# Relative logits shifted by predicated copies instead of masked products and a sum

## The edit

The one-hot table becomes a table of two bits per partition and axis, `turn`. The shift is made in two halves on VectorE. Within PSUM, the logits are overwritten by those two places on, where the bit of two is set (7 of 9 are written); the first 6 are copied to `brel`; and `brel` is overwritten by the logits one place on, where the bit of one is set. `brel` now has two buffers and holds a step's result in that step. GpSimd's products and VectorE's copy and sum are gone.

```diff
-        shift = sb("shift", 2 * QS, F32)
+        turn = sb("turn", 4, U32)
...
-                        if on(n - 1, GT):
-
-                            dve.wait_ge(sem["prod_done"], n)
-                            dve.tensor_reduce(brel[:], view(prod, 0, 128, 0, [[QS, 2 * PAIRS * KS], [1, QS]]),
-                                              AX.X, ALU.add).then_inc(sem["b_done"], 1)
                         if on(n - 2, GT):
                             dve.wait_ge(sem["exp_done"], n - 1)
                             dve.tensor_reduce(ssum[:, n8], by_pair(sp_, b0), AX.X, ALU.add
                                               ).then_inc(sem["sum_done"], 1)
                         if on(n, GT):
                             dve.wait_ge(sem["s_mm"], n + 1)
-                            need(dve, sem["prod_done"], n - 1)
-                            dve.tensor_copy(view(rel, 0, 128, b0 * PAIRS * 2 * RN, [[2 * RN, PAIRS], [1, 2 * RN]]),
-                                            view(ps_s[g % 2], 0, 128, KN, [[KR, PAIRS], [1, 2 * RN]])
-                                            ).then_inc(sem["rel_out"], 1)
+                            dve.copy_predicated(rel_at(g, 0, KS + 1), turned_by(0, KS + 1), rel_at(g, 2, KS + 1)
+                                                ).then_inc(sem["by_two"], 1)
                         if on(n - 2, GT):
                             dve.wait_ge(sem["sum_done"], n - 1)
                             need(dve, sem["norm_done"], n - 3)
                             dve.reciprocal(srcp[:, n8], ssum[:, n8]).then_inc(sem["rcp_done"], 1)
+                        if on(n, GT):
+                            dve.wait_ge(sem["by_two"], n + 1)
+                            need(dve, sem["e_done"], n - 1)
+                            dve.tensor_copy(brel_at(b0), rel_at(g, 0, KS)).then_inc(sem["rel_out"], 1)
...
+                        if on(n, GT):
+                            dve.wait_ge(sem["rel_out"], n + 1)
+                            dve.copy_predicated(brel_at(b0), turned_by(1, KS), rel_at(g, 1, KS)
+                                                ).then_inc(sem["b_done"], 1)
...
                             pool.tensor_tensor(view(erel, 0, 128, 0, [[KN, PAIRS], [KS, KS], [1, KS]]),
-                                               view(brel, 0, 128, 0, [[KS, PAIRS], [0, KS], [1, KS]]),
-                                               view(brel, 0, 128, PAIRS * KS, [[KS, PAIRS], [1, KS], [0, KS]]),
+                                               view(brel, 0, 128, b1 * 2 * PAIRS * KS, [[2 * KS, PAIRS], [0, KS], [1, KS]]),
+                                               view(brel, 0, 128, b1 * 2 * PAIRS * KS + KS,
+                                                    [[2 * KS, PAIRS], [1, KS], [0, KS]]),
                                                ALU.add).then_inc(sem["e_done"], 1)
...
-                        if on(n, GT):
-                            pool.wait_ge(sem["rel_out"], n + 1)
-                            need(pool, sem["b_done"], n)
-                            for ax in range(2):
-
-                                last = pool.tensor_tensor(
-                                    view(prod, 0, 128, ax * PAIRS * KS * QS, [[KS * QS, PAIRS], [QS, KS], [1, QS]]),
-                                    view(rel, 0, 128, b0 * PAIRS * 2 * RN + ax * RN, [[2 * RN, PAIRS], [1, KS], [1, QS]]),
-                                    view(shift, 0, 128, ax * QS, [[0, PAIRS], [0, KS], [1, QS]]), ALU.mult)
-                            last.then_inc(sem["prod_done"], 1)
...
-    shift = np.concatenate([(QS - 1 - part[:, None] % QS == np.arange(QS)),
-                            (QS - 1 - (part[:, None] // QS) % QS == np.arange(QS))], axis=1).astype(np.float32)
+    steps = np.stack([QS - 1 - part % QS, QS - 1 - part // QS % QS], axis=1)
+    turn = np.concatenate([steps // 2, steps % 2], axis=1).astype(np.uint32)
```

More of the change, by code:

```diff
@@ L87, in conv_preact_program @@
 def conv_preact_program(nc, x_in, wqkv_in, wout_in, rel_in, wconv_in, bias_in, ident_in, gsum_in,
-                        shift_in, edge_in, own_head_in, x1_dram, out):
+                        turn_in, edge_in, own_head_in, x1_dram, out):
     with ExitStack() as ctx:
@@ L303, in _ @@
                     sp.dma_start(gsum[:], gsum_in).then_inc(w_loaded, 16)
-                    sp.dma_start(shift[:], shift_in).then_inc(w_loaded, 16)
+                    sp.dma_start(turn[:], turn_in).then_inc(w_loaded, 16)
                     sp.dma_start(edge[:], edge_in).then_inc(w_loaded, 16)
@@ L389, in conv_preact_program @@
         with ExitStack() as pb:
-            names = ("zf_done", "zh_done", "zl_done", "q_mm", "k_mm", "kf_done", "qb_done", "s_mm", "rel_out", "prod_done",
+            names = ("zf_done", "zh_done", "zl_done", "q_mm", "k_mm", "kf_done", "qb_done", "s_mm", "rel_out", "by_two",
                      "b_done", "e_done", "s2_done", "max_done", "sub_done", "exp_done", "sum_done", "rcp_done",
@@ L406, in conv_preact_program @@
             NS = PAIRS * KN
-            rel = sb("rel", 2 * PAIRS * 2 * RN, F32, pb)
-            prod = sb("prod", 2 * PAIRS * KS * QS, F32, pb)
-            brel = sb("brel", 2 * PAIRS * KS, F32, pb)
+            brel = sb("brel", 2 * 2 * PAIRS * KS, F32, pb)
             erel = sb("erel", NS, F32, pb)
@@ L654, in _, with rel_at, turned_by, brel_at @@
                 link = [linker(dve, gn_sem[b]["step_done"]) for b in range(B)]
+                def rel_at(g, step, cols):
+                    return view(ps_s[g % 2], 0, 128, KN + step, [[KR, PAIRS], [RN, 2], [1, cols]])
+                def turned_by(bit, cols):
+                    return view(turn, 0, 128, 2 * bit, [[0, PAIRS], [1, 2], [0, cols]])
+                def brel_at(b):
+                    return view(brel, 0, 128, b * 2 * PAIRS * KS, [[2 * KS, PAIRS], [KS, 2], [1, KS]])
                 def body(u, s, slot, on):
@@ L1153 @@
         "groups": groups,
-        "shift": shift,
+        "turn": turn,
         "edge": np.concatenate([first, final], axis=1).astype(np.float32),
```

## What the kernel has to compute

```python
x = x + _L0_conv_ref(_gn(x), ...)
x = x + _L1_conv_ref(_gn(x), ...)

# inside layer 0
def relative_logits_1d(q, rel_k):
    r = (rel_k.shape[0] + 1) // 2
    logits = jnp.einsum('bxyd,rd->bxyr', q, rel_k)
    logits = rel_to_abs(logits.reshape(b * h, w, 2 * r - 1)).reshape(b, h, w, r)
    return jnp.broadcast_to(logits[:, :, None, :, :], (b, h, r, w, r))

attn = jnp.einsum('bnd,bmd->bnm', q, k)
attn = attn + rel_pos_emb(q, rel_height, rel_width) + FIXED_MASK
attn = jax.nn.softmax(attn, axis=-1)
out = jnp.einsum('bnm,bmd->bnd', attn, v)
```

## The kernel as it stood

| | before |
|---|---|
| time, median of 3 runs | 3522.76 us (3522.46 to 3523.82) |
| the profiled execution: time, span | 3521.84 us, 3520.1 us |
| busy in the span: PE / DVE / ACT / POOL | 93% / 94% / 80% / 75% |
| 120 to 1200 us (attention): PE / DVE / ACT / POOL busy | 1041.97 / 1065.22 / 937.74 / 922.56 us of 1080 |
| 1400 to 2300 us (attention): PE / DVE / ACT / POOL busy | 869.89 / 883.59 / 807.59 / 786.51 us of 900 |
| granted TensorE clock, mean of the core | 0.991 |
| L884 POOL products: count, busy, mean | 1024, 502.8 us, 512 ns |

### Profiler output for the unedited kernel

The page is one execution under the profiler, slowest core; times in us unless marked ns, Lnnn a source line. Parts: engine busy times, 40 slices in busy tenths (PEclk is TensorE's granted clock), DMA queues, the critical chain, the costliest instruction groups (busy, mean ns, idle before and its releaser), DMA issues. The chain is left out here.

```text
span 3520.1 us, 135736 instructions
## 1 busy us (share of the span) xinstructions
PE 3280.4 (93%) x55822; PEld 2222.0 (63%) x55822; DVE 3314.1 (94%) x5655; ACT 2810.3 (80%) x4951; POOL 2643.7 (75%) x3839
## 2 busy tenths in 40 slices
PE   0699999999999999899999999999699999999999
PEld 0477777777777777677777777777244444444444
DVE  9799999999999999999999999999799888888887
ACT  0788888888888889799999999998667777777774
POOL 1688888888888878788888888888556665656664
PEclk9999999999999999999999999999799999999999
DMA  9334433443344333233333333332433443434332
GB/s 401 105 108 120 123 117 108 120 123 117 107 121 123 111 87 93 75 93 93 93 93 93 93 93 93 93 92 71 161 135 147 154 156 148 150 150 158 150 147 86
DMA packets 433702, 431.58 MB, mean 123 GB/s; under 512 B 10176, under 2 KB 406336, under 8 KB 414656
## 3 DMA queue, kind: packets, MB, share of 16 engines
q1 hardware_dynamic: 433088, 422.91, 37.3%
HBM read 288.39 MB, written 134.48 MB: 120 GB/s over the span
## 5 line engine op out<-in xcount | busy, mean ns | idle before, releaser
L1117 POOL TENSOR_TENSOR sb_tf<-sb_cf 128x1024 f32<-128x1024 f32 x256 | 610.1, 2384 | 416.0 <-DVE sb_tl L1098 386.7
L595 PEld LDWEIGHTS ps_s<-sb_kf,sb_qb 128*64 128x64 f32 x16384 | 523.5, 138 | 186.0 <-issue 111.0
L726 DVE TENSOR_TENSOR sb_qb<-ps_q,sb_own_head 128x1024 f32<-128x1024 f32 x512 | 621.0, 1213 | 10.5 <-PE ps_q L532 10.1
L1003 PE MATMUL ps_c<-sb_th,sb_wc_h 128*128 128x512 f16 x1536 | 586.2, 382 | 23.6 <-DVE sb_tl L1098 23.6
L595 PE MATMUL ps_s<-sb_kf,sb_qb 128*64 128x54 f32 x16384 | 592.0, 225 | 14.2 <-issue 9.0
L868 POOL TENSOR_TENSOR sb_erel<-sb_brel 128x288 f32<-128x288 f32 x512 | 351.3, 686 | 315.3 <-DVE sb_brel L668 272.9
L1003 PE MATMUL ps_c<-sb_th,sb_wc_l 128*128 128x512 f16 x1536 | 585.3, 381 | 0.0
L1003 PE MATMUL ps_c<-sb_tl,sb_wc_h 128*128 128x512 f16 x1536 | 585.1, 381 | 0.0
L884 POOL TENSOR_TENSOR sb_prod<-sb_rel,sb_shift 128x192 f32<-128x192 f32 x1024 | 502.8, 512 | 1.4 <-DVE sb_rel L677 1.4
L1032 ACT CAST sb_th<-sb_tf 128x1024 f16<-128x1024 f32 x256 | 263.9, 1043 | 274.5 <-POOL sb_tf L1117 273.4
L1098 DVE TENSOR_TENSOR sb_tl<-sb_tf,sb_th 128x1024 f16<-128x1024 f32 x256 | 424.6, 1659 | 17.1 <-ACT sb_th L1032 17.1
(11 more groups left out here) (131 smaller groups left out, 7564.4 us busy)
## 6 DMA issues: line engine op xcount, KB each, us to landing
sb_xc<-x SPq DMA_DIRECT2D x64, 1280.0 KB, 5.4
sb_x<-rows SPq DMA_DIRECT2D x128, 512.0 KB, 4.0
x<-sb_x SPq DMA_DIRECT2D x128, 512.0 KB, 3.8
out<-sb_oc SPq DMA_DIRECT2D x64, 1024.0 KB, 3.9
sb_xb<-rows SPq DMA_DIRECT2D x124, 520.0 KB, 5.9
sb_abuf<-rows SPq DMA_DIRECT2D x16, 2048.0 KB, 12.3
sb_st<-rows SPq DMA_DIRECT2D x64, 512.0 KB, 5.1
sb_xb<-rows SPq DMA_DIRECT2D x4, 780.0 KB, 11.0
```

The costliest lines, as they stand in the source:

```text
L595: last = pe.matmul(s_at, qb[:, qc:qc + QB], kf[:, kc:kc + KR], start=True, stop=True)
L726: dve.tensor_tensor(view(qb, 0, 128, vh * QBW + p * NW * QB, [[QB, NW], [QN, HEADS], [1, QN]]), view(ps_q, 0, 128, 0, [[QN, NW], [0, HEADS ...
L1003: last = pe.matmul(m_at, wt[:, tap], t_at(z), start=(c == 0), stop=(c == 8))
L1117: pool.tensor_tensor(tf[:, k * TF:(k + 1) * TF], view(cf, 0, 128, c0 + ra * W, [[2 * W, PAIRROWS], [1, W]]), view(cf, 0, 128, c0 + rb * W, ...
```

## A guess before measuring

VectorE, busy 98 to 99%, was taken to bound the attention, with TensorE a close second. 512 x 0.13 gave about 65 us, less TensorE's share about 55 us: 3468 us, range 3438 to 3552.

## On the chip

The edit saved 0.8% of the run time.

| | before, same chip | after |
|---|---|---|
| time, median of 6 runs | 3524.15 us (3522.46 to 3525.14) | 3496.28 us (3493.61 to 3496.82) |
| span of the profiled execution | 3520.1 us | 3495.0 us |
| busy PE / DVE / ACT / POOL | 93% / 94% / 80% / 75% | 94% / 93% / 81% / 62% |

The ratio is 0.992 (95% interval 0.9907 to 0.9933): faster by 28 us.

What follows compares the result with a forecast made beforehand.

Steps and rivals of the forecast that it cites:

- a predicated copy costs what a plain copy of its size does: VectorE, attention: if a predicated copy streams one element a cycle, start distance is elements/0.96 + 70 ns.
- The rival, twice the time an element: VectorE: a predicated copy takes two cycles an element, adding 0.217 us a step; about 3556 us; chance of slower 0.28.
- the three operations cost 0.53 us from start to start against 0.68 us for the two old ones: VectorE, each group step: new operations 0.19 + 0.17 + 0.17 us replace reduction 0.46 and copy 0.22 us.
- the term of 0.145 us saved a step: VectorE, attention: three new operations replacing the reduction and the copy of relative logits save 0.145 us a group step.
- each step of the second half saves 0.145 us, and the one without statistics 0.08 us: VectorE, attention: 0.145 us saved a step; 0.08 us in the no-statistics step, where part of the exponential wait stays.
- TensorE's floor takes the rest: TensorE, attention: its shortest group step, 4.26 us, and its couplings take some of about 65 us, leaving about 55.

## Afterwards

### Why the prediction was right in its direction and twice too large

The forecast was 55 us, and 28 us were measured (25.1 us between the spans of the two profiled executions). The attention has two halves: the first also takes the moments of staged rows on VectorE, the second doesn't. The main cause of the 25 us: in the first half, where VectorE is busy for 988 of 1000 us, the new operations are 0.098 us a step cheaper than the old ones (a unit of four steps 18.52 to 18.13 us), which gives about 18 us (20.7 us over 56 units, less 2.8 us lost ahead of the first). In the second half a loop through ScalarE, VectorE and GpSimd sets the pace, and the change shortens it by only 0.10 us a unit (17.71 to 17.61 us), which gives about 7 us.

- **That a predicated copy costs what a plain copy of its size does: right.** The prediction's formula (from the old copy, 144 elements in 297 ns) gives about 264 and 247 ns for 112 and 96 elements; they took 269 and 255 ns. The plain copy beside them took 257 ns for 96. The rival, twice the time an element (217 ns more a step) and a slower kernel, fell with that.
- **That the three operations cost 0.53 us from start to start against 0.68 us for the two old ones: right in themselves** (0.51 against 0.67 us). But the term of 0.145 us saved a step was too large, since the neighbours weren't free. The row update behind the plain copy takes 476 ns, not 433, and its successor starts 0.39 us later, not 0.35. What follows the reciprocal starts after 0.13 us, not 0.11. That leaves 0.10 us, and 0.098 were measured. With the copies moved away from the row update, it took 432 ns again. The Trainium skill's page Perfetto Trace Analysis, section Optimizing Scalar/DVE Operations, says that the write-acknowledgement half of an instruction's access overhead overlaps with the next instruction; the trace agrees in that operations of 0.44 us without a dependence are followed 0.36 us after their start.
- **That each step of the second half saves 0.145 us, and the one without statistics 0.08 us: this step failed.** By it a unit of the second half should have lost 3 x 0.145 + 0.08 = 0.515 us, some 32 us over 62 units; it lost 0.10, and the half 6.8 us. VectorE's work was summed where a loop counts: exponential (ScalarE), exponential sum to maximum two steps later (VectorE), subtraction (GpSimd), and back through ScalarE's two steps with 1.34 us normalisations. In VectorE's piece of that loop the new operations stand twice and the removed reduction stood once, so it grew by 0.27 us (6.57 to 6.84). The products' absence in front of the subtraction gave 0.37 us: before, GpSimd's products and not the maximum were what the subtraction waited for, so GpSimd, which the prediction had set aside as not the bound, lay in the loop. Four experiments on the kernel after bear this out. Taking 0.80 us of VectorE's work out of each unit outside the loop left the second half at 17.60 us; 0.47 us more ahead of GpSimd's subtraction raised it to 18.05; moving one set of copies out of VectorE's piece lowered it to 17.29; 0.50 us less of ScalarE's work lowered it to 17.32.
- **That TensorE's floor takes the rest: the wrong limiter.** The prediction took 10 us off for TensorE, whose shortest step of 4.26 us makes 17.04 us a unit. Two of these runs went below 17.61 us a unit with TensorE's work unchanged, and none reached 17.04. What holds those two at 17.3 us was not tried.
- **The time lies in the stated range of 3438 to 3552 us by the range's width, not by the mechanism of the second half.** A slip in the sum made the miss smaller, too: its own terms (0.145 us a step, and 0.08 us in one step of four over half of the stage) make 0.137 us a step and 70 us, where it has 0.13 and 65.
- The Trainium skill, page Perfetto Trace Analysis, section Identifying the Most-Contended Engine, says that the most-contended engine is the one with the highest occupancy, and is to be optimised first; for TensorE it goes by other measures. In the first half that held. In the second half VectorE was 97% busy (822.06 of 850 us from 1500 to 2350), ScalarE 91% and GpSimd 69%, yet taking 0.80 us of VectorE's work a unit from outside the loop did nothing; where the two differ, the measurement decides.

### What to carry to other kernels

When several engines are over 90% busy, the sum of the busiest one is only a bound: write down the loop over one period (which wait ends last, and what that engine waited for before) and count what a change adds to and removes from that loop, each operation as often as it stands in it. Moving an operation out of the loop can be worth more than making it cheaper (moving two copies behind the maximum took 0.32 us off a unit of the second half, where the whole change had taken 0.10; in the first half, which that loop doesn't hold, the move cost 0.24), and a loop through an engine with idle time is lengthened by whatever stands ahead of its part. Do this for each regime of the kernel; here the halves of one stage had different limits.

### What of the hardware was not expected

A row update on VectorE that reads PSUM and SBUF (256 elements) took 433 ns behind a reciprocal of 8 elements and 476 ns behind a copy from PSUM to SBUF; with the copy moved away it took 432 ns. Why it stretches was not looked into. Two dependent copies of 96 elements, side by side, start 0.28 us apart, and 0.17 us is what the first costs with independent work behind it.

Twice a short idle stretch of TensorE was followed by its lower clock. In the kernel after, it stood idle for 2.90 us until 149.39 us, and the granted clock was 0.50 (1.2 GHz) from 150 to 153 us. In the run with half of one normalisation left out, it stood idle for 1.96 us until 674.56 us, the granted clock was 0.50 from 677 to 679 us, and that unit took 20.60 us, where 18.13 is the median.
